# One padded transpose for the shift rows, and the value products in two blocks per group

## The edit

The shift is laid out as 32 columns of a zero-padded 128x128 tile and transposed at once, into the last 128 columns of the bank that unit 7 uses (that unit is 384 wide). ScalarE places it with four copies of 128 columns instead of one of 512; each is scaled by a column of constants that is one for the eight rows of its tile of queries and zero elsewhere, so that the operand has 32 shift rows instead of 8, block-diagonal, and the contraction of the transposed scores grows from 104 to 128 rows. The copies stand ahead of exponential 7 instead of behind it and behind the evacuation of the output. The banks now alternate over groups, too. The four calls of `values`, which stood ahead of unit 0 and behind units 2, 4 and 7, become two pairs, behind units 0 and 5.

```diff
 BIG = 1.0e30
 
 ROWS = 3 * HG * D
-ROWS_SHIFTED = ROWS + 2 * HG
+ROWS_SHIFTED = ROWS + 2 * HG * NT
 
 
 MAX_UNITS = [(0, (0, 1)), (0, (2, 3)), (1, (0, 1)), (1, (2, 3)), (2, (0, 1, 2, 3)), (3, (0, 1, 2, 3))]
...
 EXP_UNITS = [(3, (0,)), (3, (1,)), (3, (2,)), (3, (3,)), (2, (0,)), (2, (1,)), (2, (2,)), (2, (3,)),
              (1, (0, 1)), (1, (2, 3)), (0, (0, 1, 2, 3))]
 NV = len(EXP_UNITS)
-SHIFT_PLACE = 8
-
-
-def exp_bank(v):
-
-    return v % 2 if v < SHIFT_PLACE else (v + 1) % 2
+SHIFT_UNIT = 7
+
+
+def exp_bank(g, v):
+
+    return (g + v) % 2
 
 
 
...
 
 IDENT, MASK, SEL, TRI, REV = 0, P, 2 * P, 2 * P + (NP - 1) * P, 2 * P + (NP - 1) * P + EG * EG
 ONES = REV + E
-NCONST = ONES + HG
+TILE = ONES + HG
+NCONST = TILE + NT
 
 
 def follower(b, g, stage):
...
     c[:, TRI:TRI + EG * EG] = (np.arange(EG)[None, :] < np.arange(EG)[:, None]).astype(np.float32).reshape(1, -1)
     c[:, REV:REV + E] = E - np.arange(E)
     for j in range(HG):
-        c[ROWS + j, ONES + j] = c[ROWS + HG + j, ONES + j] = 1.0
+        c[ROWS + j:ROWS_SHIFTED:HG, ONES + j] = 1.0
+    for t in range(NT):
+        c[2 * HG * t:2 * HG * (t + 1), TILE + t] = 1.0
     return c
 
 
...
         qk_split = sb("qk_split", [P, 2, 2, T], F32R)
         vraw = sb("vraw", [P, NT, C])
         negmax = sb("negmax", [P, 2, NT, HG])
-        shift = sb("shift", [P, NT, 2 * HG])
+        shift = sb("shift", [P, P])
         o_raw = sb("o_raw", [P, G, T])
         rsum = sb("rsum", [P, NT, H])
         oT_hi = sb("oT_hi", [P, T], F32R)
...
         weights_hi, weights_lo = sem("weights_hi"), sem("weights_lo")
         operands_cleared, ones_placed, half_set = sem("operands_cleared"), sem("ones_placed"), sem("half_set")
         scores_ready, maxes_done = sem("scores_ready"), sem("maxes_done")
-        shift_hi, shift_split = sem("shift_hi"), sem("shift_split")
+        shift_hi, shift_split, shift_cleared = sem("shift_hi"), sem("shift_split"), sem("shift_cleared")
         shift_in_psum, shift_placed = sem("shift_in_psum"), sem("shift_placed")
         st_ready, exps_done, masks_done = sem("st_ready"), sem("exps_done"), sem("masks_done")
         pv_done, o_evacuated = sem("pv_done"), sem("o_evacuated")
...
                                             start=False, stop=True)
                 last.then_inc(scores_ready, 1)
 
-            def shift_rows(b, g):
-
-                n = b * G + g
-                pe.wait_ge(shift_split, n + 1)
-                if not (isinstance(n, int) and n == 0):
-
-                    pe.wait_ge(exps_done, n * NV + (SHIFT_PLACE - 1 - NV))
-                for t in range(NT):
-                    last = nc.tensor.transpose(ps_b[0][0:2 * HG, P * t:P * t + P], shift[:, t, :], ident)
-                last.then_inc(shift_in_psum, 1)
-
-            def scores_T(b, g, v):
+            def shift_rows(b, g, bank):
+
+                pe.wait_ge(shift_split, b * G + (g + 1))
+                nc.tensor.transpose(ps_b[bank][:, T - P:T], shift[:, :], ident).then_inc(shift_in_psum, 1)
+
+            def scores_T(b, g, v, shift_of=None):
 
                 k, heads = EXP_UNITS[v]
                 n = b * G + g
                 if v == 0:
-                    pe.wait_ge(shift_placed, n + 1)
-                if v == SHIFT_PLACE + 1 and not (isinstance(n, int) and n == B * G - 1):
-                    pe.wait_ge(shift_placed, n + 2)
-                elif not (isinstance(n, int) and n == 0 and v < 2):
-
-                    pe.wait_ge(exps_done, n * NV + (v if v == SHIFT_PLACE else v - 1))
+                    pe.wait_ge(shift_placed, n * NT + NT)
+                if not (isinstance(n, int) and n == 0 and v < 2):
+
+                    pe.wait_ge(exps_done, n * NV + (v - 1))
+                if shift_of:
+                    shift_rows(*shift_of, exp_bank(g, v))
                 width = P * (k + 1)
-                bank = ps_b[exp_bank(v)]
+                bank = ps_b[exp_bank(g, v)]
                 for i, j in enumerate(heads):
                     last = nc.tensor.matmul(bank[:, i * width:i * width + width],
                                             km[0:ROWS_SHIFTED, g, j, P * k:P * k + P],
...
                             scores(*ahead[m])
 
                     scores_ahead(0)
+                    scores_T(b, g, 0)
                     if has_before:
                         values(*before, 3)
-                    scores_T(b, g, 0)
+                        values(*before, 2)
                     if g == 0 and stage:
                         pe.wait_ge(xn_ready, b + 2)
                         transpose_tiles(use("xT"), xn)
...
                     if g == 1 and stage:
                         project_T(use("q"), 0)
                     scores_T(b, g, 2)
-                    if has_before:
-                        values(*before, 2)
                     scores_T(b, g, 3)
                     scores_ahead(2)
                     if g == 1 and tail:
                         o_transposes(b - 1, 3, use("otr3"))
                     scores_T(b, g, 4)
+                    scores_T(b, g, 5)
                     if has_before:
                         values(*before, 1)
-                    scores_T(b, g, 5)
+                        values(*before, 0)
                     scores_ahead(3)
                     if g == 1 and stage:
                         project_T(use("k"), 1)
                     scores_T(b, g, 6)
                     scores_ahead(4)
-                    scores_T(b, g, 7)
-                    if has_before:
-                        values(*before, 0)
-                    if follower(b, g, stage):
-                        shift_rows(*follower(b, g, stage))
+                    scores_T(b, g, SHIFT_UNIT, follower(b, g, stage))
                     if g == 3 and tail:
                         pe.wait_ge(xf_ready, b)
                         transpose_tiles(use("xfT"), xf)
...
                 scores(0, 0, u)
             for u in range(NU // 2):
                 scores(0, 1, u)
-            shift_rows(0, 0)
+            pe.wait_ge(shift_cleared, 1)
+            shift_rows(0, 0, 1)
             iteration(0, tail=False, stage=True)
             with pe.Fori(1, B - 1) as b:
                 iteration(b, tail=True, stage=True)
...
                 nc.scalar.activation(vraw[:, :, :].rearrange("p t c -> p (t c)"), bank_of(number), ACT.Identity
                                      ).then_inc(misc_evacuated, 1)
 
-            def place_shift(b, g):
+            def place_shift(b, g, bank):
 
                 act.wait_ge(shift_in_psum, b * G + (g + 1))
-                nc.scalar.activation(qd[ROWS:ROWS_SHIFTED, g, :], ps_b[0][0:2 * HG, :], ACT.Identity
-                                     ).then_inc(shift_placed, 1)
+                for t in range(NT):
+                    nc.scalar.activation(qd[ROWS:ROWS_SHIFTED, g, P * t:P * t + P],
+                                         ps_b[bank][0:ROWS_SHIFTED - ROWS, T - P:T], ACT.Identity,
+                                         scale=cst[0:ROWS_SHIFTED - ROWS, TILE + t:TILE + t + 1]
+                                         ).then_inc(shift_placed, 1)
 
             def exponentials(b, g, v):
                 k, heads = EXP_UNITS[v]
...
                     act.wait_ge(pv_done, n * NT - k)
                 act.wait_ge(st_ready, n * NV + (v + 1))
                 width = P * (k + 1)
-                src = ps_b[exp_bank(v)][:, 0:len(heads) * width].rearrange("p (h q) -> p h q", q=width)
+                src = ps_b[exp_bank(g, v)][:, 0:len(heads) * width].rearrange("p (h q) -> p h q", q=width)
                 nc.scalar.activation(pt[:, k, heads[0]:heads[0] + len(heads), T - width:T], src, ACT.Exp
                                      ).then_inc(exps_done, 1)
 
...
                 for g in range(G):
                     before = (b, g - 1) if g else (b - 1, G - 1)
                     for v in range(NV):
+                        if v == SHIFT_UNIT and follower(b, g, stage):
+                            act.wait_ge(st_ready, (b * G + g) * NV + (v + 1))
+                            place_shift(*follower(b, g, stage), exp_bank(g, v))
                         exponentials(b, g, v)
-                        if v == SHIFT_PLACE - 1 and g == 1 and not tail:
+                        if v == SHIFT_UNIT and g == 1 and not tail:
                             act.wait_ge(weights_lo, 3)
-                        if v == SHIFT_PLACE - 1 and (tail or g):
+                        if v == SHIFT_UNIT and (tail or g):
                             if tail and g == 1:
                                 act.wait_ge(misc_ready, use("otr3") + 1)
                             evacuate_o(*before)
-                        if v == SHIFT_PLACE - 1 and follower(b, g, stage):
-                            place_shift(*follower(b, g, stage))
                         if v == 2 and g == 0 and not stage:
                             gate_exponentials(0, ROUTED_EARLY)
                         if v == 0 and g == 0 and stage:
...
```

(8 more changed lines are left out.)

## The computation

```python
q = (x @ Wq.T + bq).reshape(B, T, H, D)   # k, v alike
scores = jnp.einsum('bqhd,bkhd->bhqk', q, k) * attn_scale[0]
scores = jnp.where(mask[None, None], -jnp.inf, scores)   # blocks of 64: causal within one
attn = jax.nn.softmax(scores, axis=-1)
out = jnp.einsum('bhqk,bkhd->bqhd', attn, v).reshape(B, T, C)
...   # output projection, layer norms and residuals, routed and shared experts
```

## Baseline

| | before |
|---|---|
| median of 3 runs | 652.78 us (652.7 to 653.39) |
| the profiled execution | 650.73 us, span 648.7 us |
| granted TensorE clock, mean | 0.956 |
| TensorE matmul busy | 593.9 us (92%) |
| VectorE busy | 474.7 us (73%) |
| ScalarE busy | 361.6 us (56%) |
| GpSimd busy | 305.8 us (47%) |

### Its profile

One profiled execution on the slowest core, in us unless ns is written; L12 is line 12 of the kernel. 1 busy time (PEld: TensorE's weight loads), 2 busy tenths in 40 slices (PEclk: granted clock), 3 DMA queues, 4 the chain that ended last, 5 costly groups with the idle time before them and its releaser, 6 DMA issues.

```text
span 648.7 us, 12440 instructions
## 1 busy us (share of the span) xinstructions
PE 593.9 (92%) x3688; PEld 387.4 (60%) x3688; DVE 474.7 (73%) x949; ACT 361.6 (56%) x641; POOL 305.8 (47%) x449
## 2 busy tenths in 40 slices
PE   3588999999999999999999999888998879999993
PEld 2254556566566566556556656446877557787772
DVE  3785776976976876876867768884697977767764
ACT  3056666666665666666556666535556345555451
POOL 5724443544544544534633543542473435546653
PEclk9579999999999999989989999859999999999997
DMA  8311211221221220220220322000102011011001
GB/s 272 94 35 22 53 26 24 53 57 21 52 57 21 51 58 19 51 60 15 51 62 2 61 35 100 2 32 1 34 1 82 1 50 49 2 49 49 16 0 33
DMA packets 20717, 28.35 MB, mean 44 GB/s; under 512 B 4272, under 2 KB 9040, under 8 KB 20560
## 3 DMA queue, kind: packets, MB, share of 16 engines
q1 hardware_dynamic: 20688, 28.00, 17.7%
HBM read 9.11 MB, written 6.29 MB: 24 GB/s over the span
## 4 chain that ended last, share of the span: by engine, by line
PE 67%; DVE 14%; POOL 8%; issue 5%; ACT 4%; DMA 1%; SPq 0%; POOLq 0%; ACTq 0%; DVEq 0%
PE ps_b L471 12%; PE ps_o L487 11%; PE ps_a L438 10%; PE ps_a L441 4%; DVE negmax L936 4%; PE ps_a L398 4%; PE ps_a L400 4%; PE ps_a L399 4%; PE ps_m L497 2%; POOL km L1376 2%; DVE after L903 2%; PE ps_o L398 2%; POOL rstd L1253 2%; PE ps_o L399 2%; PE ps_o L400 2%
## 5 line engine op out<-in xcount | busy, mean ns | idle before, releaser
L748 ACT ACTIVATE pt<-ps_b 128x512 f32<-128x512 f32 (+1 forms) x352 | 191.5, 558 | 128.6 <-PE ps_b L471 124.7
L936 DVE TENSOR_REDUCE negmax<-ps_a 128x2 f32<-128x1024 f32 (+2 forms) x192 | 196.9, 1040 | 43.1 <-PE ps_a L441 41.1
L471 PE MATMUL ps_b<-qd,km 104*128 104x256 f32 (+3 forms) x512 | 168.7, 389 | 5.4 <-ACT pt L748 4.1
L1376 POOL TENSOR_TENSOR km<-pt,km 128x512 fp32r<-128x512 f32 x72 | 92.9, 1290 | 90.7 <-ACT km L839 89.7
L471 PEld LDWEIGHTS ps_b<-qd,km 104*128 104x128 f32 x512 | 85.2, 195 | 75.1 <-ACT pt L748 37.5
L1276 POOL TENSOR_SCALAR_AFFINE_SELECT pt<-pt 64x512 f32<-64x512 f32 x128 | 88.2, 689 | 76.8 <-ACT pt L748 56.6
L438 PE MATMUL ps_a<-km,qd 96*128 96x512 f32 (+1 forms) x352 | 114.8, 401 | 10.4 <-DMA km<-qk_split 7.2
L487 PE MATMUL ps_o<-pt,vaug 128*32 128x512 f32 (+3 forms) x1024 | 99.7, 465 | 2.3 <-POOL pt L1281 2.3
L832 ACT ACTIVATE pt<-ps_a,b13c 128x512 f32<-128x512 f32 x72 | 49.4, 688 | 63.2 <-PE ps_a L400 62.3
L1170 DVE SCALAR_TENSOR_TENSOR pt<-ps_a,b13c,pt 128x512 f32<-128x512 f32 x64 | 47.8, 747 | 35.8 <-PE ps_b L616 31.3
L438 PEld LDWEIGHTS ps_a<-km,qd 96*128 96x128 f32 x352 | 63.2, 199 | 15.4 <-issue 7.3
(11 more groups left out here) (151 smaller groups left out, 864.1 us busy)
## 6 DMA issues: line engine op xcount, KB each, us to landing
qd<-qk_split SPq DMA_DIRECT2D x32, 128.0 KB
km<-qk_split SPq DMA_DIRECT2D x128, 32.0 KB
qd<-qk_split SPq DMA_DIRECT2D x32, 64.0 KB
km<-qk_split SPq DMA_DIRECT2D x128, 16.0 KB
xfT_kept<-xfs_hi SPq DMA_DIRECT2D x8, 256.0 KB, 2.1
xfT_kept<-xfs_lo SPq DMA_DIRECT2D x8, 256.0 KB, 2.2
xfT_hi<-xfT_kept SPq DMA_DIRECT2D x8, 256.0 KB, 3.1
xfT_lo<-xfT_kept SPq DMA_DIRECT2D x8, 256.0 KB, 3.4
```

Source lines behind the costliest of these rows:

```text
L471: last = nc.tensor.matmul(bank[:, i * width:i * width + width], km[0:ROWS_SHIFTED, g, j, P * k:P * k + P], qd[0:ROWS_SHIFTED, g, 0:width], ...
L748: nc.scalar.activation(pt[:, k, heads[0]:heads[0] + len(heads), T - width:T], src, ACT.Exp).then_inc(exps_done, 1)
L936: nc.vector.tensor_reduce(negmax[:, g % 2, t, heads[0]:heads[0] + len(heads)], src, AX.X, ALU.max, negate=True).then_inc(maxes_done, 1)
L1376: nc.gpsimd.tensor_tensor(h_lo[p % 3], hbuf[p % 3], h_hi[p % 3].bitcast(F32), ALU.subtract).then_inc(h_split, 1)
```

## On the chip

Change in run time: +7.2%.

The kernel after takes 701.59 us (median of 4 runs, 697.49 to 703.28) against 653.0 us (652.7 to 653.39): 1.072 times as long, 95% interval 1.068 to 1.077. The profiled execution took 697.49 us.

The account below looks back on a forecast made before the run. TensorE's order of work was taken to set attention's time; 1.2 us of waiting against 0.9 saved loses 0.2 to 0.3 us per group, less overlap about 5 us. Forecast 658 us, range 640 to 669.

Parts of the forecast that it names:

- The direction: Whole kernel: slightly slower, 658 us against 649; chances 0.59 slower, 0.31 faster, 0.10 within 0.2%.
- What the change saves: TensorE in attention: 0.9 us less work per group, 29 us over 32 groups, if nothing else waited.
- A missing switch: TensorE, values blocks: about 0.15 us to enter and 0.19 to leave; two blocks fewer save about 0.68 us per group.
- The four transposes: TensorE, shift: four cost 0.53 us with the leaving, one about 0.12, which saves some 0.2 us per group.
- The copies: ScalarE ahead of exponential 7: four take 0.8 to 1.0 us together, stretching units 7 to 10 by 0.3 to 0.6.
- the price of the waits: TensorE, per group: 0.85 us of added stall around units 7 to 10 and 0.35 at units 4 and 5, 1.2 together.
- strongest way to a gain: Groups 0 and 2: other matrix work fills gaps, small copies overlap, half the saving survives, about 639 us; chance of faster 0.31.
- The pairing: Values blocks in each group: two blocks fewer save about 0.68 us, but units 4 and 5 stall 0.35 us more.

## Afterwards

### Why the prediction was too low by 44 us

The direction and the main idea were right: TensorE would do less, and wait more than it saved, mostly on ScalarE around units 7 to 10. The size was not: 5 us were forecast, 49 measured (653.0 to 701.6).

**What the change saves** was right as far as the rows show it. A missing switch between blocks of values and scores was put at 0.15 us to enter and 0.19 to leave; in the kernel after, two blocks together took 1.64 us instead of 1.00 and 0.78, and 0.79 instead of 0.57 and 0.36, so 0.14 us saved for each entry; the leaving wasn't read apart. The four transposes, 0.53 us with the switch behind them, became one of 0.21.

**The copies** were put at 0.8 to 1.0 us for four; they took 1.10. By them the time from unit 7 to unit 10 was to grow by 0.3 to 0.6 us: in group 1 it went from 2.73 to 3.19 us and in group 3 from 3.21 to 3.69, as forecast, and in group 2 it became shorter, from 3.51 to 3.18.

**The step that failed** is the price of the waits. It was put at 1.2 us per group, 0.85 of it around units 7 to 10, against 0.9 saved; in groups without a fall of the clock a group lost 1.07 us net (4.28 per batch), so the waits came to about 2 us (an estimate: 1.07 and the 0.9 saved). For group 0 it named other matrix work that might fill the gaps, as its strongest way to a gain. That work is the transposes of the attention output, and they read what ScalarE evacuates from PSUM. The change leaves the evacuation behind four copies and exponential 7, so the filling itself waited, 2.1 us per batch, 14.7 us in seven; from unit 7 to unit 10 group 0 took 4.51 us instead of 3.31. The prediction followed the exponentials' banks and never followed the evacuation to its reader.

**The main cause** of the longer time is this late evacuation: with it alone moved ahead of the copies, the kernel took 676.6 us against 651.6 before, 1.036 times as long instead of 1.072, about 24 of the 49 us. Half of that is shorter groups (52.04 us per batch instead of 53.56); the other half is put down to the clock, which then stood at half for 30.7 us of attention instead of 54.6. The move sets the evacuation earlier than the old order had it: from unit 7 to unit 10 a batch then takes 12.0 us in all, 12.8 before the change. So some 6 of the 24 us (an estimate, 8 x 0.75) are a gain beyond undoing the loss.

**The pairing** of the values blocks was to save about 0.68 us per group and lose some of it by waits where a block had left. Alone, on the old kernel, it cost 18 us (669.8 against 651.6), 2.55 us per batch, with no more time at half the clock than before. In the stretch that the last block left, nothing came back: from unit 7 to unit 10 group 3 took 3.21 us with the block and 3.21 without, for ScalarE sets that stretch. Each of the two pairs alone cost: the large blocks 663.5 us and the small ones 670.2 against 652.6. In groups without a fall that is 1.79 and 1.37 us per batch, and 2.55 for both, so their prices can't be added. The copies cost little once the evacuation stood ahead of them: that kernel was 6.8 us over the pairing alone.

**The clock** had no term in the sum. In attention, from 45 us on, the granted clock stood at half for 54.6 us, against 27.3 before; the pair of large blocks then took 3.2 us instead of 1.7. Groups without a fall account for about 34 of the 47 us between the two spans (8 batches, each 4.28 us longer), which leaves 13 to the clock, an estimate that no run isolates. A run that filled the wait of group 0 with repeated products took 695.3 us, not clearly less: the 4 falls behind that wait were gone, but the clock stood at half for 61.4 us, half of it behind other waits, at the turn from group 3 to group 0.

The two halves of the change nearly add up: the new shift with the old order of values took 681.5 us, 30 more than before, with 58.0 us at half the clock, and 30 and 18 make 48.

### What to carry to other kernels

When an instruction is put ahead of others on an engine, follow every later result of that engine to its reader: the copy that matters may be one that the change doesn't mention. Work that fills a wait is free where it stands and is paid for where it is moved to; joining two blocks to save a switch pays only if the stretch that a block leaves is bound by the engine that it leaves. Where the tensor engine is busy nearly all the time, price a new wait of 2 us at more than 2 us, since half the clock may follow it, as it did here behind 4 of 7.

### What was not expected of the hardware

Waits of 2.1 us were followed by half the clock, for 3.4 or 6.8 us, in four of seven batches of the kernel after, though TensorE was busy for 87% of the span; the same wait in the other three was not. Several waits of 0.5 to 1 us close together, at the turn from group 3 to group 0, were followed by it at 5 of 7 turns. Four copies of 32 rows by 128 columns took 1.10 us on ScalarE, one of 8 rows by 512 took 0.58, and one of 128 rows by 512 took 0.60: the same 512 columns cost 0.5 us more in four instructions, and the number of rows hardly counts. The four copies also read a column of factors each, whose share wasn't measured.
